# Order of the rows on partitions, and the row store in two transfers, in a Fourier layer kernel

**Profiler page.** The page is one execution under the profiler, slowest core; times in us unless marked ns, Lnnn a source line. Parts: engine busy times, 40 slices in busy tenths (PEclk is TensorE's granted clock), DMA queues, the critical chain, the costliest instruction groups (busy, mean ns, idle before and its releaser), DMA issues.

```text
span 534.2 us, 12883 instructions
## 1 busy us (share of the span) xinstructions
PE 449.8 (84%) x4992; PEld 393.9 (74%) x4992; DVE 364.6 (68%) x673; ACT 377.6 (71%) x994; POOL 301.2 (56%) x313
## 2 busy tenths in 40 slices
PE   0789999999999999999999999677669699898770
PEld 0678888888888888888888888466558588788660
DVE  3647697696696696696796773443277487788770
ACT  1789878878888888778788797584727497878200
POOL 3266966967867868768768769963122442350000
PEclk9999999999999999999999999977979899999855
DMA  8900474764764765755756746755599999999967
GB/s 351 432 40 0 133 266 100 265 241 104 275 216 141 272 205 156 264 203 164 260 172 196 262 157 212 260 167 183 173 429 352 301 323 268 232 277 276 260 150 157
DMA packets 10188, 118.75 MB, mean 222 GB/s; under 512 B 2832, under 2 KB 2832, under 8 KB 2960
## 3 DMA queue, kind: packets, MB, share of 16 engines
q1 hardware_dynamic: 10128, 117.93, 68.0%
HBM read 67.58 MB, written 50.33 MB: 221 GB/s over the span
## 4 chain that ended last, share of the span: by engine, by line
PE 52%; DVE 18%; ACT 15%; issue 5%; DMA 4%; SPq 2%; POOL 1%; DVEq 0%; ACTq 0%
DVE work L454 10%; PE bank L570 9%; PE bank L583 7%; ACT work L405 7%; PE bank L655 6%; PE bank L630 6%; PE bank L556 5%; PE bank L632 5%; PE bank L601 5%; PE bank L602 4%; PE bank L644 3%; ACT bd L387 3%; SPq L249 2%; DMA ubuf<-low_rows 2%; ACT spec L421 2%
## 5 line engine op out<-in xcount | busy, mean ns | idle before, releaser
L454 DVE TENSOR_TENSOR work<-bank,work 128x512 f32<-128x512 f32 x128 | 140.9, 1171 | 49.0 <-PE bank L556 48.7
L405 ACT ACTIVATE work<-bank,mb 128x128 f32<-128x128 f32 x512 | 158.1, 490 | 19.9 <-PE bank L570 18.0
L570 PEld LDWEIGHTS bank<-const,bd 128*128 128x128 f32 x1024 | 127.6, 195 | 17.8 <-issue 15.9
L441 ACT ACTIVATE bd<-spec 32x256 f32<-32x256 f32 x256 | 106.1, 415 | 46.1 <-PE bank L632 42.6
L570 PE MATMUL bank<-const,bd 128*128 128x128 f32 x1024 | 134.8, 279 | 2.8 <-ACT work L405 2.8
L364 POOL TENSOR_TENSOR ubuf<-work,mb 128x512 f32<-128x512 f32 x64 | 82.3, 1286 | 44.0 <-issue 40.8
L460 DVE BATCH_NORM_STATS2 mb<-work 128x6 f32<-128x256 f32 x256 | 87.7, 448 | 8.6 <-DMA work<-x_in_dram 8.6
L317 POOL TENSOR_SCALAR bd<-work 128x512 f32<-128x512 f32 x64 | 74.8, 1170 | 32.9 <-PE bank L570 27.1
L556 PE MATMUL bank<-const,ubuf 128*128 128x128 f32 x512 | 80.3, 290 | 14.7 <-DVE work L454 12.3
L556 PEld LDWEIGHTS bank<-const,ubuf 128*128 128x128 f32 x512 | 66.1, 196 | 26.7 <-issue 26.6
L365 POOL TENSOR_TENSOR ubuf<-work,mb 128x512 f32<-128x512 f32 x64 | 82.4, 1288 | 0.0
(11 more groups left out here) (47 smaller groups left out, 501.2 us busy)
## 6 DMA issues: line engine op xcount, KB each, us to landing
work<-x_in_dram SPq DMA_DIRECT2D x16, 2048.0 KB
out_dram<-work SPq DMA_DIRECT2D x16, 1024.0 KB, 5.5
low_rows<-work SPq DMA_DIRECT2D x128, 128.0 KB
work<-w_dram SPq DMA_DIRECT2D x8, 2048.0 KB, 9.1
work<-low_rows SPq DMA_DIRECT2D x5, 2048.0 KB, 12.4
out_dram<-work SPq DMA_DIRECT2D x40, 256.0 KB, 4.9
ubuf<-low_rows SPq DMA_DIRECT2D x3, 2048.0 KB, 11.1
out_dram<-ubuf SPq DMA_DIRECT2D x24, 256.0 KB, 5.0
```

The costliest lines, as they stand in the source:

```text
L405: last = nc.scalar.activation(F[:, 1:FW, ch], a_bank[g % 2][:, c * H:(c + 1) * H], ACT.Copy, scale=rstd[:, par * C + ch:par * C + ch + 1])
L441: last = nc.scalar.activation(BD[v % BDN][part, :, :, to * B:(to + 1) * B], sn[part, s, u * KQ:(u + 1) * KQ], ACT.Copy)
L454: nc.vector.tensor_tensor(rows, t_bank[m % 2][:, :].rearrange("p (c w) -> p c w", w=W), rows, ALU.add).then_inc(added, 1)
L570: last = nc.tensor.matmul(a_bank[g % 2][:, c * H:(c + 1) * H], XC[g % NXC][:, c, :], along_h, start=True, stop=True)
```

**Starting point.**

| | before |
|---|---|
| median of 3 runs | 532.96 us (529.06 to 536.1) |
| profiled execution: time, span | 535.98 us, 534.2 us |
| TensorE busy | 449.8 us, 84% of the span |
| ScalarE busy | 377.6 us, 71% |
| VectorE busy | 364.6 us, 68% |
| GpSimd busy | 301.2 us, 56% |
| data moved by DMA | 118.75 MB, 222 GB/s over the span |
| chain that ended last | TensorE 52%, VectorE 18%, ScalarE 15%, issue 5%, DMA 4%, SyncE's queue 2% |

**Reference program.**

```python
def _L0_conv_ref(x, w1, w2):          # x is (16, 128, 128, 32) float32: image, h, w, channel
    xc = jnp.transpose(x, (0, 3, 1, 2))
    ft = jnp.fft.rfft2(xc, axes=(-2, -1)) / scale
    ft = ft.at[:, :, :m1, :m2].set(_compl_mul2d(ft[:, :, :m1, :m2], w1c))      # m1 = m2 = 32
    ft = ft.at[:, :, -m1:, :m2].set(_compl_mul2d(ft[:, :, -m1:, :m2], w2c))    # einsum bctq,dctq->bdtq
    out = jnp.fft.irfft(ft, n=W, axis=-1) * scale      # along w only: h stays in modes
    return jnp.transpose(out, (0, 2, 3, 1))

x = x + _L0_conv_ref(_gn(x), w1, w2)                   # _gn: each channel of an image normalised over h and w
```

**Modification.** On the partitions a step's rows were ordered by half, group, image; they are now ordered by half, image, group. The order is set by the rows' place in `low_rows`, and in the result by a permutation matrix that takes the identity's place as the constant operand of the transposes in `to_modes`. A half of a step's rows then goes to the output as one transfer of 64 rows of 16 KB, with a destination of three dimensions (image, group, row), where it went as four transfers of 16 rows.

```diff
+    by_image = np.zeros((P, P))
+    for s, g, b in np.ndindex(2, G4, B):
+        by_image[s * LOW + g * B + b, s * LOW + b * G4 + g] = 1.0
-    both = np.concatenate([along_h, hilbert, cos_both, sin_both, back2, np.eye(P), minus_eye], 1)
+    both = np.concatenate([along_h, hilbert, cos_both, sin_both, back2, np.eye(P), minus_eye, by_image], 1)
...
-NCONST = H + W + 2 * MODE + 2 * MODE + 2 * W + P + C
+NCONST = H + W + 2 * MODE + 2 * MODE + 2 * W + P + C + P
...
                         for g in range(G4):
-                            row = ((i - 1) * G4 + g) * B + b
+                            row = ((i - 1) * B + b) * G4 + g
                             sp.dma_start(low_rows[:, row * PIX:(row + 1) * PIX],
                                          X[b % XS][lo + g * NI:lo + (g + 1) * NI]).then_inc(x_out[b % XS][i], 16)
...
                 for s in range(2):
-                    for g in range(G4):
-                        part = slice(s * LOW + g * B, s * LOW + (g + 1) * B)
-                        dst = out[:, s * (H - M1) + NI * g + n].rearrange("b w c -> b (w c)")
-                        sp.dma_start(dst, L[n % LS][part]).then_inc(l_out[n % LS], 16)
+                    dst = out.rearrange("b (j g n) w c -> j n b g (w c)", g=G4, n=NI)[3 * s, n]
+                    sp.dma_start(dst, L[n % LS][s * LOW:(s + 1) * LOW]).then_inc(l_out[n % LS], 16)
...
-                    sp.wait_ge(l_out[(n - 2) % LS], 16 * 2 * G4 * ((n - 2) // LS + 1))
+                    sp.wait_ge(l_out[(n - 2) % LS], 16 * 2 * ((n - 2) // LS + 1))
...
                         last = nc.tensor.transpose(bank[4 + j % 2][:, d * P:(d + 1) * P], MB[:, dp * P:(dp + 1) * P],
-                                                   eye)
+                                                   by_image)
```

More of the change, by code:

```diff
@@ L112, in build @@
         cut, at = [], 0
-        for n in (H, W, 2 * MODE, 2 * MODE, 2 * W, P, C):
+        for n in (H, W, 2 * MODE, 2 * MODE, 2 * W, P, C, P):
             cut.append(const[:, at:at + n])
             at += n
-        along_h, hilbert, cos_both, sin_both, back2, eye, minus_eye = cut
+        along_h, hilbert, cos_both, sin_both, back2, eye, minus_eye, by_image = cut
         spec = sb("spec", NI * ROW2)
@@ L297, in _ @@
                 if n >= 2 and n + 1 < NI:
-                    sp.wait_ge(l_out[(n - 2) % LS], 16 * 2 * G4 * ((n - 2) // LS + 1))
+                    sp.wait_ge(l_out[(n - 2) % LS], 16 * 2 * ((n - 2) // LS + 1))
                     load_rows(n + 1)
             for s in range(LS):
-                sp.wait_ge(l_out[s], 16 * 2 * G4 * len(range(s, NI, LS)))
+                sp.wait_ge(l_out[s], 16 * 2 * len(range(s, NI, LS)))
         @block.gpsimd
```

**Estimate beforehand.** The prediction took TensorE to bound the kernel where the change acts, with the DMA engines nearly full but not the limit. It summed 533 + 0.2 (constants) - 4 (tail) - 1 (stalls) = 528 us, range 520 to 534 us.

**Effect.** The edit cost 3.3% of the run time.

The changed kernel took 550.14 us (median of 4 runs, 545.83 to 553.35) beside 531.25 us for the kernel before in the same session (529.06 to 536.1). The ratio is 1.0334, with a 95% interval of 1.0278 to 1.0391: slower by 3.3%.

The account below looks back on a forecast made before the run.

Parts of the forecast that it names:

- TensorE sets the pace: From about 400 us on, TensorE was held to bound the kernel, busy 17.3 to 18.1 of every 20 us at full clock.
- a neighbour of the limit: From about 400 us on, the DMA engines, 0.93 to 0.96 busy but carrying only 257 to 274 GB/s, were not the limit.
- The step that failed: In the seven earlier steps, removing six of eight store issues was priced at nothing, as they lie beside TensorE's work.
- The stalls without a releaser: Faster stores may thin out traffic beside TensorE's stalls, worth 0 to 4 us, of which 1 was counted.
- The tail: After the last store's issue, two transfers should need 9 us, not 9.3 of issues and 4 of landing: about 4 us off.
- 0.2 us for 64 KB more of constants: In the constants loaded first, 64 KB more on 2 MB and more were to cost some 0.2 us.
- The way to a slower kernel: A megabyte handed over at once fills the queues ahead of other fetches: 543 us; slower by over 2% had chance 0.07.
- Its 14 us: In the slower case, the mixing products' 7.0 us of stalls triple, adding 14 us in 533 - 4 + 14 = 543 us.

**Why the prediction was wrong.**

The main cause: the two large transfers hand over a step's 2 MB in 1.18 us where eight small ones took 9.27 us, the 2 MB reload follows at once, and the packets that bring TensorE its next instructions land late behind this burst. In the seven steps between the first store and the last TensorE stood still five times, 20.0 us in all, where the kernel before has one such stall of 4.5 us. The numbers of instructions done before these stalls lie whole multiples of 256 apart, and each stall ended 1.2 to 1.6 us after a 16 KB packet of instructions had landed. The first of the five, 2.6 us, comes behind the first step's store, where the kernel before has its own; the other four, 17.4 us, begin 7 to 12 us after a store was issued. The seven steps grew by 16.1 us. The long stalls grew by 15.4 us and the shorter waits without a releaser shrank, so that 11 us are left; TensorE's work at a lower granted clock (0.90 for 0.93) adds about 3 us and VectorE's some 2 us.

Two runs bear it out. With the two large transfers kept but spread over the step by waits on the additions, and the reload held until four additions are done, the kernel took 530.3 us, a ratio of 0.9966 (0.993 to 1.0003) to the kernel before. With the new row order kept but eight transfers of 16 rows again, each over 16 images, it took 528.4 us, a ratio of 0.9933 (0.9892 to 0.9975). The seven steps took 121.6 and 120.1 us there, against 136.6 us in the changed kernel and 120.5 us before. Holding back the reload alone left 545.2 us.

- That TensorE sets the pace and that the DMA engines are a neighbour of the limit was right for the data: after the first step, whose rows both kernels wait for, no row came late in the changed kernel. It missed that TensorE's instructions come over the same engines: what landed in its longest stall was one packet of them among 115 of data.
- The step that failed: the six issues a step that the change removes were held to lie beside TensorE's work in the first seven steps, and so were priced at nothing. The issues cost TensorE nothing, but their slowness paced the transfers. Without it the seven steps grew from 120.5 to 136.6 us.
- The stalls without a releaser were to thin out, worth 1 us. They were read as waiting on general traffic, and less of it was hoped for. The DMA share did fall, from 0.91 to 0.75 over the seven steps, and the long stalls grew by 15.4 us. With the two transfers handed over apart the share was 0.82, higher than in the changed kernel, and the long stalls summed to 5.8 us: the runs point to how much is queued at the moment a block is wanted, not to the mean share.
- The tail was to lose 4 us, because two large transfers would land in 9 us: 5.5 us for the first, as in the first stage, and 3.5 us for the second, which no row shows. The last pair landed 6.7 and 10.8 us after the first one's issue. From the last store's issue to the end the tail lost 2.3 us (13.46 to 11.16 us), and not for the reason given: with eight transfers in the new row order it was 11.19 us. The row order shortened it.
- 0.2 us for 64 KB more of constants was harmless: the table landed 8.4 us after issue at 528 KB and at 464 KB.
- The way to a slower kernel was named: a megabyte handed over at once fills the queues ahead of all else that the engines fetch. It was priced at 543 us with a chance of 0.07. The mechanism was right. Its 14 us were to come from tripling the 7.0 us of idle time ahead of the second mixing product; that went to 12.6 us, and two of the five long stalls lay ahead of other products. The 4 us tail gain taken off them was too much, and the chance far too low: the kernel before already had a 4.54 us stall, right where a 2 MB load of weights met the landing of the first step's store, which asked what a burst in every step would do.

One part stays open. The profiled runs differ by 9.8 us (16.1 us in the steps, -2.3 us in the tail, -4.0 us before the first step's store), the medians by 18.9 us. The -4.0 us is a run's scatter, since the old row order with an early reload reached that store at 396.5 us as well (400.2 us in the kernel before and 396.3 us in the changed one); the other 5 us or so lie in runs that have no profile. And that the packet waits in the engines' queues behind the rows is inferred: the trace shows when it moves and lands, not when it was asked for. The five late packets began 6.3 to 9.4 us after TensorE had entered the block before theirs, the others, behind the first late one, 0.4 to 4.6 us after it. By the page "DMA: Bandwidth & Descriptors" of the Trainium skill, section "Queues, rings and completion order", an engine takes turns between its queues and finishes a whole packet before it switches; no run here shows how long one such turn is.

**What to carry to other kernels.**

Many small issues that lie beside the critical engine are not a cost to remove by themselves: their pace may be what keeps short, urgent transfers on time, the engines' own instructions above all. Where an unrolled stream stalls with no releaser, count its instructions up to the stall and look for an instruction packet that lands there; if the count steps by 256, spread the large transfers over the step with waits on work that is done anyway. Give a transfer's destination an outermost size of 16 when it is regrouped.

**What the hardware showed that was not expected.**

- A late block of instructions stops TensorE even in the middle of a group without any wait, for up to 4.95 us, and it went on 1.2 to 1.6 us after the packet had ended. The sixteen long stalls of four further runs (the reload held back, the reload early, eight transfers over all engines, two transfers apart) each over 1.5 us, end the same way, at counts a multiple of 256 apart.
- With an outermost size of 4 in the destination a 2 MB store kept 0.24 of the DMA engines busy and moved 103 GB/s; with 16 there 0.79 and 187 GB/s. With transfers of 16 rows and the same row order on the partitions, that grouping made the difference between 528 and 600 us.
- With an outermost size of 16, the last store ran faster in the new row order, with two transfers and with eight. The stretch from its issue to the end (length, busy times, clock, DMA share, GB/s) in the kernel before:

```profile
520.74:534.20 13.46, 0.00 (x0) 0.00 (x0) 0.00 (x0) 0.00 (x0) 0.00 (x0) 0.54 0.76 156
```

in the changed kernel, with two transfers:

```profile
532.84:544.00 11.16, 0.00 (x0) 0.00 (x0) 0.00 (x0) 0.00 (x0) 0.00 (x0) 0.50 0.76 188
```

and with the new row order and eight transfers:

```profile
517.21:528.40 11.19, 0.00 (x0) 0.00 (x0) 0.00 (x0) 0.00 (x0) 0.00 (x0) 0.50 0.79 187
```

Why rows from partitions four apart or from 64 in a row leave faster than 16 neighbours was not tried.
